# Attention with FFN on one core: the row maximum as two contraction rows, value products by region, block-diagonal Q written by DMA

## The chip, the cores and the metric

One core of one Trainium2 chip runs the whole program. The metric is the device time of one execution in microseconds (us); the kernel before took 542.28 us (median of three runs, 540.3 to 543.1). Engines work side by side and meet at semaphores: PE is TensorE (matmuls; PEld are its weight loads), DVE VectorE, ACT ScalarE, POOL GpSimd; SP issues nearly all DMAs of this program, in one in-order stream (SPq).

## The reference, cut to what matters

There are 8 batches of 128 tokens with 512 features, 16 heads, and 4 components per head of 8 values each.

```
x = x + xattn(layernorm(x), ctx, ctx)
x = x + ffn(layernorm(x))               # silu(x Wg^T) * (x Wu^T), then Wd^T; 1376 hidden columns
xattn: qh, kh, vh = interfere(proj(...))  as [b, head, token, d=8, m=4]
  scores[q, k, m] = sum_d qh[q, d, m] kh[k, d, m] / sqrt(8)     # one 128x128 square for each m
  weights = softmax over k;  out[q, d, m] = sum_k weights[q, k, m] vh[k, d, m];  out Wo^T + bo
```

All of it is in float32. The kernel splits most matmul operands into a high and a low part and multiplies high x high, high x low and low x high.

## The kernel before, in words

All engines walk one list of steps, g = -4, -3, ... (`plan()`). Steps 0 to 127 are the 128 pairs (batch, head), 16 steps to a batch. In a step TensorE does, in this order:

- the **A product** (L804) of head g: Q stacked (96 rows: 3 split parts x 8 values for each of 4 components) as weights times a block-diagonal K operand `Kbd` of 512 columns. DVE reduces its 128x512 result to 4 maxima per query (L642).
- the **jobs** placed at this step: projections (`product`, 12 matmuls of 512 columns, L774), transposes (4 matmuls), the output projection, and `shift`.
- the **B product** (L892) of head e = g - LAG_B, with LAG_B = 12: K stacked as weights times the block-diagonal Q operand `Qbd`. Then the **shift product** (L894) adds minus the maximum to the same PSUM bank: a selection matrix `sel` (64 rows) times `nmbd`, 512 columns. ACT takes the exponential of the sum into `PT` (L550).
- the **value products** (V, L911) of head g - 14: 8 records of 128x32 weights times 128 columns, a head in each step. Three heads fill a region of PSUM, which ACT copies to `reg` (L559) when the region is complete; there are 6 regions to a batch.

A and B have two PSUM banks each: A of head g waits until the maximum of head g-2 is taken, B of head e until the exponential of head e-2 is done. `Kbd` and `Qbd` hold 4 heads and are in two buffers each. GpSimd builds both (`spread`, L421): four masked copies of 4 heads each from `Kst` or `Qst`.

The maxima reach TensorE in halves of 8 heads: DVE splits them into `nm`, the `shift` job transposes them (L860), ACT makes `nmbd` of them in 4 masked copies (L528).

`Kst` and `Qst` of a batch come about in a `stack` job: 4 transposes (L857), high part by ACT, low part by DVE, three DMAs of 256 KB into the DRAM scratch `scr` (L332), SP waits until these have landed (`sp.wait_ge(stack_written...)`, L334), and then loads 768 KB back (L344). Because SP is in order, nothing behind that wait is issued before it ends. In batch b's 16 steps the jobs of the next batch stand at the steps (numbered 0 to 15 inside a batch) proj_k and xT 1, stack_k 3, proj_q 5, stack_q 8, proj_v 15; the results of earlier batches at norm_out_0 11, norm_out_1 15, oT 1, out 2, norm2 3 and x2T 6.

Around step 115 SP loads three blocks of FFN weights (`load_weights`, L308, L310; the third waits at L306 for the split of the first, which DVE does at step 120), and at step 129 the first half of the FFN input (`load_x2`, 2 x 1024 KB, L314) and a fourth block. The FFN itself (from some 365 us on) is not touched.

Of the kernel before, what the change touches and what calls it, by code (L numbers as in the profile page):

```python
# [22 lines left out]
LAG_B = 12  # L23
LAG_V = LAG_B + 2
HALF = H // 2
KST = 3
PTN = 3
# [8 lines left out]
def region_last(r):  # L36
# [8 lines left out]
RESULTS = dict(shift_0=9, shift_1=18,   # L45
               norm_out_0=27, norm_out_1=31, oT=33, out=34, norm2=35, x2T=38)
# [5 lines left out]
BLOCKS = dict(gate=(16, 20), up=(17, 22), split=25)  # L52


def plan():
# [17 lines left out]
    for b in range(B):  # L73
# [12 lines left out]
        place(t + RESULTS["shift_0"], "shift", b, 0)  # L86
        place(t + RESULTS["shift_1"], "shift", b, 1)
# [19 lines left out]
def build(nc, x, ctxT, Wq, Wk, Wv, WoT, bq, bk, bv, bo, mix, amp, WgT, WuT, WdT, out):  # L107
# [16 lines left out]
    with ExitStack() as ctx:  # L124
# [20 lines left out]
        Kst = [sb("Kst0", [ROWS, H, S], F32R)]  # L145
# [10 lines left out]
        Qbd = [sb(f"Qbd{i}", [ROWS, GH, M, S], F32R) for i in range(2)]  # L156
        Kst += [sb(f"Kst{i}", [ROWS, H, S], F32R) for i in range(1, KST)]
# [6 lines left out]
        selc = sb("selc", [64, HALF])  # L164
# [3 lines left out]
        mask64 = sb("mask64", [64, M])  # L168
        sel = sb("sel", [64, HALF, P], F32R)
# [15 lines left out]
        mx = sb("mx", [P, M, H])  # L185
        nm = sb("nm", [P, M, 2, HALF], F32R)
        nmbd = [sb(f"nmbd{i}", [64, M, S], F32R) for i in range(2)]
# [49 lines left out]
        x1_written = sem("x1_written")  # L237

# [9 lines left out]
        bd_built = [sem("kbd_built"), sem("qbd_built")]  # L248
# [37 lines left out]
        def _(sp):  # L286
# [30 lines left out]
            for g in steps:  # L317
                for j in at.get(g, []):
# [8 lines left out]
                    if j[0] == "stack":  # L327
                        w = j[1]
                        ended(sp, *j)
                        own = scr[w, b % 2]  # L330
                        for part, src in enumerate(((kqH, kqL, kqH), (kqH, kqH, kqL))[w]):
                            sp.dma_start(own[:, part].rearrange("m d h t -> (d h) m t"),  # L332
                                         src[w][:, :, :].bitcast(F32)).then_inc(stack_written[w], 16)
# [6 lines left out]
                        if b >= ring:  # L340

                            sp.wait_ge((b_ready, a_ready)[w], H * (b - ring + 1))
                            sp.wait_ge(bd_built[w], M * KB * (b - ring + 1))
                        sp.dma_start((Kst, Qst)[w][b % ring][:, :, :].rearrange("p h t -> p (h t)").bitcast(F32),  # L344
# [47 lines left out]
        def _(pool):  # L392
# [13 lines left out]
            def spread(w, q):  # L406

                b, u = q // KB, q % KB
                ring = (KST, 2)[w]
                pool.wait_ge(stack_in[w][b % ring], 16 * (b // ring + 1))  # L410

                since(pool, (a_ready, b_ready)[w], GH * (q - 1))
                st, bd = ((Kst, Kbd), (Qst, Qbd))[w]
                if (w, q) == (QW, 0):

                    ended(pool, "bias_out")
                    pool.wait_ge(wo_low, 1)
                if (w, q) == (KW, 0):
                    pool.wait_ge(dve_setup, 2)
                for m in range(M):  # L420
                    pool.tensor_scalar(bd[q % 2][:, :, m, :], st[b % ring][:, GH * u:GH * u + GH, :].bitcast(F32),  # L421
                                       mask96[:, m:m + 1], 1.0, ALU.mult, ALU.mult).then_inc(bd_built[w], 1)
# [10 lines left out]
            spread(KW, 0)  # L433
            for q in range(KB * (B + 2) + 2):
# [6 lines left out]
                if 0 <= q - 2 < KB * B:  # L441
                    spread(QW, q - 2)
                if q + 1 < KB * B:
                    spread(KW, q + 1)

        @block.scalar
        def _(act):
# [29 lines left out]
            for g in steps:  # L477
                for j in at.get(g, []):
# [42 lines left out]
                    if j[0] == "shift":  # L521
                        _, b, half = j
                        k = 2 * b + half
# [47 lines left out]
        def _(dve):  # L571
# [18 lines left out]
            def shift_masks():  # L590
                dve.tensor_reduce(mask64[:, :], ident[0:64, 0:64].rearrange("p (m j) -> p m j", m=M),
                                  AX.X, ALU.add).then_inc(dve_setup, 1)
                dve.tensor_reduce(selc[:, :], ident[0:64, 0:64].rearrange("p (j h) -> p h j", h=HALF),
                                  AX.X, ALU.add).then_inc(dve_setup, 1)
                dve.wait_ge(dve_setup, 4)
                dve.tensor_copy(sel[:, :, :], selc[:, :].unsqueeze(2).broadcast_to([64, HALF, P])
                                ).then_inc(dve_setup, 1)

# [39 lines left out]
            for g in steps:  # L638
                if 0 <= g < B * H:
                    b, h = divmod(g, H)  # L640
                    dve.wait_ge(a_ready, g + 1)
                    dve.tensor_reduce(mx[:, :, h], PS[:, g % 2, :].rearrange("p (m t) -> p m t", m=M),  # L642
                                      AX.X, ALU.max, negate=True).then_inc(max_ready, 1)
                for j in at.get(g, []):
# [94 lines left out]
                if 0 <= b < B and h in (HALF - 1, H - 1):  # L739
                    k = 2 * b + h // HALF  # L740
                    mine = mx[:, :, h + 1 - HALF:h + 1]
                    dve.wait_ge(max_ready, g + 1)
                    if k:
                        multiplied(dve, "shift", (k - 1) // 2, (k - 1) % 2)
                    dve.tensor_copy(nm[:, :, 0, :], mine).then_inc(nm_ready, 1)
                    dve.wait_ge(nm_ready, 2 * k + 1)
                    dve.tensor_tensor(nm[:, :, 1, :], mine, nm[:, :, 0, :].bitcast(F32), ALU.subtract
# [19 lines left out]
        def _(pe):  # L767
# [28 lines left out]
            for g in steps:  # L796
                if 0 <= g < B * H:
# [3 lines left out]
                    if h % GH == 0:  # L801
                        pe.wait_ge(bd_built[KW], M * (g // GH + 1))
# [4 lines left out]
                for j in at.get(g, []):  # L807
# [50 lines left out]
                    if j[0] == "shift":  # L858
                        pe.wait_ge(nm_ready, 2 * (2 * j[1] + j[2]) + 2)
                        last = pe.transpose(ps[0:64, 0:S], nm[:, :, :, :].rearrange("p m s h -> p (m s h)").bitcast(F32),  # L860
# [21 lines left out]
                if 0 <= e < B * H:  # L882
# [3 lines left out]
                    if h % GH == 0:  # L886
                        pe.wait_ge(bd_built[QW], M * (e // GH + 1))
                    if h % HALF == 0:
                        ended(pe, "shift", b, h // HALF)
                        pe.wait_ge(dve_setup, 5)  # L890
                    since(pe, exp_ready, e - 1)
                    pe.matmul(PS[:, 2 + e % 2, :], Kst[b % KST][:, h, :],  # L892
                              Qbd[e // GH % 2][:, h % GH].rearrange("p m t -> p (m t)"), start=True, stop=False)
# [3 lines left out]
                v = g - LAG_V  # L897
                if 0 <= v < B * H:
                    b, h = divmod(v, H)
                    r, i = divmod(h, PER)  # L900
                    rg = REG * b + r
                    if h == 0:
                        ended(pe, "proj", VW, b)
                    if rg < 2 and i == 0:

                        ended(pe, *order[max(n for n in range(first_jobs) if BANK[n] == 4 + rg)])
                    if i == 0:
                        since(pe, reg_ready, rg - 1)
                    pe.wait_ge(exp_ready, v + 1)
                    for m in range(M):  # L910
# [68 lines left out]
```

## Time and profile before

| | us |
|---|---|
| median of three runs | 542.28 |
| lowest, highest run | 540.3, 543.1 |
| span of the profiled execution | 540.6 |
| PE busy in the span | 509.9 (94%) |
| DVE busy | 278.8 (52%) |
| POOL busy | 194.3 (36%) |
| ACT busy | 189.1 (35%) |
| DMA, mean over the span | 110 GB/s |

The profile gives for its execution the span from first to last instruction; what lies around it is not listed apart. In the timeline a PE row's duration includes the time in which it overlaps its neighbours, so what a matmul costs is read from start to start. "Idle before" names the last releaser of a wait. A time "to landing" runs from the issue of a DMA until its semaphore.

### The profile page before, as it was taken

How to read it: one execution, taken by the hardware profiler on the slowest of the kernel's cores; microseconds unless marked ns; L12 is line 12 of the kernel's file. 1: busy time of each engine (PE TensorE's matmuls, PEld its weight loads, DVE VectorE, ACT ScalarE, POOL GpSimd, SP SyncE). 2: the span in 40 equal slices, each digit the busy share in tenths (PEclk: the TensorE clock that was granted, in tenths of full speed). 3: DMA queues.
4: the chain of work that ended last, by engine and by line, in shares of the span. 5: the costliest groups of instructions: out<-in, count | busy, mean ns of one | idle time of the engine just before them, and what ended most of it. 6: DMA issues, size and time to landing. Idle time of an engine off the chain costs nothing.

```text
span 540.6 us, 7992 instructions
## 1 busy us (share of the span) xinstructions
PE 509.9 (94%) x2940; PEld 348.8 (65%) x2940; DVE 278.8 (52%) x495; ACT 189.1 (35%) x405; POOL 194.3 (36%) x287
## 2 busy tenths in 40 slices
PE   4787779999999999999999999999999999999997
PEld 4774446465565565565664645478888878888885
DVE  3664824665656575666656487344454424222223
ACT  2341324534444445334345366513333311111110
POOL 3017553754846657656746585200000000000000
PEclk9898989999999999999999999999999999999999
DMA  7363633614706617426327057407525004000002
GB/s 232 138 186 87 173 101 86 175 52 136 196 21 176 157 41 202 109 78 184 91 85 209 20 161 267 118 21 255 160 72 149 32 1 149 8 0 1 1 1 78
DMA packets 65830, 59.58 MB, mean 110 GB/s; under 512 B 4896, under 2 KB 54048, under 8 KB 64256
## 3 DMA queue, kind: packets, MB, share of 16 engines
q1 hardware_dynamic: 65792, 59.07, 38.1%
q8 instruction: 24, 0.39, 0.3%
q14 instruction: 14, 0.11, 0.1%
HBM read 38.09 MB, written 20.97 MB: 109 GB/s over the span
## 4 chain that ended last, share of the span: by engine, by line
PE 83%; issue 5%; DMA 5%; DVE 3%; ACT 2%; SPq 1%; POOL 1%; POOLq 0%; ACTq 0%
PE PS L774 37%; PE PS L925 11%; PE PS L894 9%; PE PS L804 8%; PE PS L911 7%; PE PS L892 5%; DMA Qst<-stack_scratch 2%; DMA stack_scratch<-kqL 2%; PE PS L866 1%; PE PS L857 1%; PE PS L822 1%; DMA bcol<-in_bv_dram 1%; ACT reg L559 1%; DVE WL L602 1%; PE PS L874 1%
## 5 line engine op out<-in xcount | busy, mean ns | idle before, releaser
L421 POOL TENSOR_SCALAR Qbd<-Qst,mask 96x512 fp32r<-96x512 f32 x128 | 92.4, 736 | 67.5 <-PE PS L894 67.5
L642 DVE TENSOR_REDUCE mx<-PS 128x4 f32<-128x512 f32 x128 | 87.0, 688 | 41.4 <-PE PS L804 39.0
L550 ACT ACTIVATE PT<-PS 128x512 f32<-128x512 f32 x128 | 76.3, 596 | 76.8 <-PE PS L894 75.0
L421 POOL TENSOR_SCALAR Kbd<-Kst,mask 96x512 fp32r<-96x512 f32 x128 | 89.0, 710 | 30.9 <-DMA Kst<-stack_scratch 25.3
L804 PE MATMUL PS<-Kbd,Qst 96*128 96x512 f32 x128 | 63.5, 500 | 8.7 <-DMA Qst<-stack_scratch 6.1
L894 PE MATMUL PS<-nmbd,sel 64*128 64x512 f32 x128 | 63.6, 497 | 0.0
L892 PE MATMUL PS<-Qbd,Kst 96*128 96x512 f32 x128 | 55.8, 436 | 0.0
L911 PE MATMUL PS<-PT,Vpad 128*32 128x128 f32 x1024 | 54.5, 286 | 0.2 <-ACT PT L550 0.2
L894 PEld LDWEIGHTS PS<-nmbd,sel 64*128 64x128 f32 x128 | 23.5, 184 | 39.4 <-issue 39.4
L626 DVE SCALAR_TENSOR_TENSOR hu<-th,PS 128x512 f32<-128x512 f32 (+1 forms) x22 | 15.1, 686 | 62.4 <-ACT th L471 62.4
L804 PEld LDWEIGHTS PS<-Kbd,Qst 96*128 96x128 f32 x128 | 23.9, 188 | 34.7 <-issue 16.0
L911 PEld LDWEIGHTS PS<-PT,Vpad 128*32 128x32 f32 x1024 | 20.3, 108 | 31.1 <-issue 29.2
L471 ACT ACTIVATE th<-PS 128x512 f32<-128x512 f32 (+1 forms) x22 | 13.1, 597 | 68.5 <-PE PS L774 66.0
L458 ACT ACTIVATE hH<-hf 128x512 fp32r<-128x512 f32 (+1 forms) x22 | 13.9, 632 | 63.0 <-DVE hf L631 63.0
L774 PE MATMUL PS<-x2H,uH 128*128 128x512 f32 (+1 forms) x88 | 34.4, 391 | 0.0
L774 PE MATMUL PS<-x2H,gH 128*128 128x512 f32 (+1 forms) x88 | 34.4, 391 | 0.0
L774 PE MATMUL PS<-x2H,gL 128*128 128x512 f32 (+1 forms) x88 | 34.3, 390 | 0.0
L774 PE MATMUL PS<-x2L,uH 128*128 128x512 f32 (+1 forms) x88 | 34.3, 390 | 0.0
L774 PE MATMUL PS<-x2H,uL 128*128 128x512 f32 (+1 forms) x88 | 34.3, 390 | 0.0
L774 PE MATMUL PS<-x2L,gH 128*128 128x512 f32 (+1 forms) x88 | 34.3, 389 | 0.0
L925 PE MATMUL PS<-dH,hH 128*128 128x512 f32 (+1 forms) x88 | 34.3, 389 | 0.0
L925 PE MATMUL PS<-dL,hH 128*128 128x512 f32 (+1 forms) x88 | 34.3, 389 | 0.0
(111 smaller groups left out, 841.4 us busy)
## 6 DMA issues: line engine op xcount, KB each, us to landing
stack_scratch<-kqH SPq DMA_DIRECT2D x32, 256.0 KB, 2.8
Kst<-stack_scratch SPq DMA_DIRECT2D x8, 768.0 KB, 5.3
Qst<-stack_scratch SPq DMA_DIRECT2D x8, 768.0 KB, 5.8
stack_scratch<-kqL SPq DMA_DIRECT2D x16, 256.0 KB, 3.0
fin<-in_WgT_dram SPq DMA_DIRECT2D x10, 256.0 KB, 3.3
fin<-in_WuT_dram SPq DMA_DIRECT2D x10, 256.0 KB, 3.8
fin<-in_WdT_dram SPq DMA_DIRECT2D x10, 256.0 KB, 4.0
xin<-in_x_dram SPq DMA_DIRECT2D x8, 256.0 KB, 2.9
```

Source lines behind the costliest of these rows:

```text
L421: pool.tensor_scalar(bd[q % 2][:, :, m, :], st[b % ring][:, GH * u:GH * u + GH, :].bitcast(F32), mask96[:, m:m + 1], 1.0, ALU.mult, ALU.mu ...
L458: act.activation(hH[n % 2][0:mj, :], hf[0:mj, :], ACT.Copy).then_inc(hH_ready, 1)
L471: act.activation(th[0:mj, :], PS[0:mj, n % 2, :], ACT.Tanh, scale=0.5).then_inc(th_ready, 1)
L550: act.activation(PT[e % PTN][:, :, :], PS[:, 2 + e % 2, :].rearrange("p (m t) -> p m t", m=M), ACT.Exp, scale=DK ** -0.5).then_inc(exp_rea ...
L626: dve.scalar_tensor_tensor(out=hu[0:mj, :], in0=th[0:mj, :], scalar=1.0, in1=PS[0:mj, n % 2, :], op0=ALU.add, op1=ALU.mult).then_inc(hu_re ...
L642: dve.tensor_reduce(mx[:, :, h], PS[:, g % 2, :].rearrange("p (m t) -> p m t", m=M), AX.X, ALU.max, negate=True).then_inc(max_ready, 1)
L774: last = pe.matmul(out_, lhs(l, i), rhs(r, i), start=(k == 0), stop=(k == 3 * n - 1))
L804: pe.matmul(PS[:, g % 2, :], Qst[b % 2][:, h, :], Kbd[g // GH % 2][:, h % GH].rearrange("p m t -> p (m t)"), start=True, stop=True).then_i ...
L892: pe.matmul(PS[:, 2 + e % 2, :], Kst[b % KST][:, h, :], Qbd[e // GH % 2][:, h % GH].rearrange("p m t -> p (m t)"), start=True, stop=False)
L894: pe.matmul(PS[:, 2 + e % 2, :], sel[:, h % HALF, :], nmbd[e // HALF % 2][:, :, :].rearrange("p m t -> p (m t)"), start=False, stop=True). ...
L911: last = pe.matmul(PS[32 * m:32 * m + 32, 4 + rg % 2, 0:S], Vpad[b % 2][:, h, m, :], PT[v % PTN][:, m, :], start=(i == 0), stop=(h == regi ...
L925: last = pe.matmul(PS[:, 4 + t, :], a[n % 2][0:mj, t * S:t * S + S], c[j][0:mj, :], start=(j == 0 and k == 0), stop=(j == FB - 1 and k == 2))
```

## The change

- **Maximum as two contraction rows.** `Kst` gets two more rows of ones (98 in all), `Qbd` two more rows with the high and the low part of minus the maximum. The B product so contains the shift; the shift product, `sel`, `nmbd` and `mask64` go. The maxima go in groups of 4 heads: `shift` jobs at the steps 5, 9, 13 and 17 after a batch's first, ACT copies each transposed group once to `nmT`.
- **`Qbd` by DMA.** For each group of 4 heads SP issues 4 DMAs from the DRAM scratch (24 rows x 4 heads x 512 B = 48 KB each) onto the diagonal, and 2 DMAs of 8 KB for the two maximum rows. The rest of `Qbd` is set to zero once. GpSimd keeps only the K copies. The group for heads 4q to 4q+3 is issued at step 4q+6, ahead of that step's jobs, behind a wait for B of head 4q-5; B of head 4q stands at step 4q+10.
- **Value products by region.** The products of a region's three heads stand together at the step of its last head; `PT` has 6 buffers.
- LAG_B is 10, and the result jobs stand 2 steps earlier (first-half gate and up as well).

```diff
-LAG_B = 12
+LAG_B = 10
+GROUPS = H // 4
+BROWS = ROWS + 2
-PTN = 3
+PTN = 6
-RESULTS = dict(shift_0=9, shift_1=18,
-               norm_out_0=27, norm_out_1=31, oT=33, out=34, norm2=35, x2T=38)
+RESULTS = dict(shift=(5, 9, 13, 17),
+               norm_out_0=25, norm_out_1=29, oT=31, out=32, norm2=33, x2T=36)
-BLOCKS = dict(gate=(16, 20), up=(17, 22), split=25)
+BLOCKS = dict(gate=(14, 18), up=(15, 20), split=23)
 # SP
             for g in steps:
+                q, first = divmod(g - LAG_B, GH)
+                q += 1
+                if first == 0 and 0 <= q < KB * B:
+                    b, u = divmod(q, KB)
+                    since(sp, b_ready, GH * (q - 1))
+                    sp.wait_ge(stack_written[QW], 16 * PARTS * (b + 1))
+                    if q == 0:
+                        sp.wait_ge(qbd_zero, 2)
+                    for m in range(M):
+                        sp.dma_start(Qbd[q % 2][m * PARTS * DK:(m + 1) * PARTS * DK, :, m, :].bitcast(F32),
+                                     scr[QW, b % 2, m].rearrange("s d h t -> (s d) h t")[:, GH * u:GH * u + GH, :]
+                                     ).then_inc(qbd_in[q % 2], 16)
+                    ended(sp, "shift", b, u)
+                    for p in range(2):
+                        sp.dma_start(Qbd[q % 2][ROWS + p:ROWS + p + 1, :, :, :].rearrange("p h m t -> p (h m) t").bitcast(F32),
+                                     nmT[q % 2][GH * M * p:GH * M * (p + 1), :].bitcast(F32)).then_inc(qbd_in[q % 2], 16)
                 for j in at.get(g, []):
...
+                        if w == QW and b >= 2:
+                            for i in range(2):
+                                sp.wait_ge(qbd_in[i], 96 * 2 * (b - 1))
 # GpSimd
-                if 0 <= q - 2 < KB * B:
-                    spread(QW, q - 2)
                 if q + 1 < KB * B:
-                    spread(KW, q + 1)
+                    spread(q + 1)
+            spread(0)
+            ended(pool, "bias_out")
+            pool.wait_ge(wo_low, 1)
+            for z in Qbd:
+                pool.memset(z[0:ROWS, :, :, :].bitcast(F32), 0.0).then_inc(qbd_zero, 1)
+            pool.wait_ge(qbd_zero, 2)
+            for k in range(1, KST):
+                pool.memset(Kst[k][ROWS:BROWS, :, :].bitcast(F32), 1.0).then_inc(ones_set, 1)
 # ScalarE
-                        since(act, b_ready, HALF * (k - 1))
-                        for m in range(M):
-                            last = act.activation(nmbd[k % 2][:, m, :], ps[0:64, 0:S], ACT.Copy,
-                                                  scale=mask64[:, m:m + 1])
-                        last.then_inc(act_done, 1)
+                        since(act, b_ready, GH * (k - 2) + 1)
+                        high(nmT[k % 2][:, :], ps[0:2 * GH * M, 0:S])
 # TensorE
                     if h % GH == 0:
-                        pe.wait_ge(bd_built[QW], M * (e // GH + 1))
+                        pe.wait_ge(qbd_in[e // GH % 2], 96 * (e // GH // 2 + 1))
                     since(pe, exp_ready, e - 1)
                     pe.matmul(PS[:, 2 + e % 2, :], Kst[b % KST][:, h, :],
-                              Qbd[...], start=True, stop=False)
-                    pe.matmul(PS[:, 2 + e % 2, :], sel[:, h % HALF, :],
-                              nmbd[e // HALF % 2][:, :, :].rearrange("p m t -> p (m t)"),
-                              start=False, stop=True).then_inc(b_ready, 1)
+                              Qbd[...], start=True, stop=True).then_inc(b_ready, 1)
+                b, h = divmod(g - LAG_V, H)
+                if 0 <= b < B and h in [region_last(r) for r in range(REG)]:
+                    since(pe, reg_ready, rg - 1)
+                    for h in range(PER * r, region_last(r) + 1):
+                        v = H * b + h
+                        pe.wait_ge(exp_ready, v + 1)
+                        for m in range(M):
+                            last = pe.matmul(...)          # as before
```

## Rows read from the trace of the kernel before

**Rows 1.** The page, part 1: busy us (share of the span) and instructions.

```profile
PE 509.9 (94%) x2940; PEld 348.8 (65%) x2940; DVE 278.8 (52%) x495; ACT 189.1 (35%) x405; POOL 194.3 (36%) x287
```

**Rows 2.** Windows: stretch, us, busy by engine (count), PEclk, DMA share, GB/s.

```profile
223.27:261.18 37.91, 37.59 (x254) 22.46 (x253) 23.85 (x45) 16.68 (x39) 23.30 (x35) 1.00 0.45 122
365.60:540.60 175.00, 171.71 (x756) 140.28 (x755) 63.28 (x96) 38.61 (x67) 0.00 (x0) 1.00 0.23 70
```

**Rows 3.** Timeline of PE, one plain step: start, duration, line, product.

```profile
255.78 0.50 PE L804 MATMUL PS<-Kbd,Qst 96*128 96x512 f32 x1
256.12 0.40 PE L892 MATMUL PS<-Qbd,Kst 96*128 96x512 f32 x1
256.44 0.50 PE L894 MATMUL PS<-nmbd,sel 64*128 64x512 f32 x1
256.87 0.42 PE L911 MATMUL PS<-PT,Vpad 128*32 128x128 f32 x8
257.23 0.50 PE L804 MATMUL PS<-Kbd,Qst 96*128 96x512 f32 x1
```

**Rows 4.** Chain of waits, a projection; timeline, V of two heads in a row.

```profile
223.27 2.79 PE PS L774 x12
...
350.80 0.64 PE L911 MATMUL PS<-PT,Vpad 128*32 128x128 f32 x16
```

**Rows 5.** The page, part 5: GpSimd's Q copies and DVE's maxima.

```profile
L421 POOL TENSOR_SCALAR Qbd<-Qst,mask 96x512 fp32r<-96x512 f32 x128 | 92.4, 736 | 67.5 <-PE PS L894 67.5
L642 DVE TENSOR_REDUCE mx<-PS 128x4 f32<-128x512 f32 x128 | 87.0, 688 | 41.4 <-PE PS L804 39.0
```

**Rows 6.** Timeline of PE: the transposes of stack_k, then of stack_q.

```profile
238.19 0.60 PE L857 MATMUL PS<-ident,kq 128*128 128x128 f32 x4
...
249.02 0.60 PE L857 MATMUL PS<-ident,kq 128*128 128x128 f32 x4
```

**Rows 7.** Timeline of SP, the same batch: start and duration of each issue.

```profile
240.56 0.38 SPq L332 DMA_DIRECT2D stack_scratch<-kqH  x1
...
244.72 0.33 SPq L344 DMA_DIRECT2D Kst<-stack_scratch  x1
...
248.25 0.64 SPq L357 DMA_DIRECT2D x_scratch<-oTL  x1
251.00 1.76 SPq L332 DMA_DIRECT2D stack_scratch<-kqH  x2
...
255.62 0.33 SPq L344 DMA_DIRECT2D Qst<-stack_scratch  x1
```

**Rows 8.** DMA issues from 223 to 262 us: KB, median us to landing.

```profile
Qst<-stack_scratch SPq DMA_DIRECT2D x1, 768.0 KB, 5.5
...
x_scratch<-xres SPq DMA_DIRECT2D x1, 256.0 KB, 2.0
...
cin<-in_ctxT_dram SPq DMA_DIRECT2D x1, 256.0 KB, 6.0
```

**Rows 9.** Timeline of PE at the first batch's end; windows behind it.

```profile
75.88 0.56 PE L804 MATMUL PS<-Kbd,Qst 96*128 96x512 f32 x1 [3.85 <-DMA Qst<-stack_scratch]
...
80.00:82.00 2.00, 2.00 (x6) 1.61 (x5) 0.08 (x1) 0.00 (x0) 0.00 (x0) 0.50 0.00 0
82.00:84.00 2.00, 2.00 (x10) 1.55 (x9) 0.34 (x1) 0.00 (x0) 0.00 (x0) 0.75 0.00 0
```

**Rows 10.** Start: POOL clears Vpad, and builds K group 1.

```profile
1.45 3.55 POOL L399 MEMSET Vpad<- 128x2048 f32 x2
...
43.65 2.69 POOL L421 TENSOR_SCALAR Kbd<-Kst,mask 96x512 fp32r<-96x512 f32 x4
```

**Rows 11.** SP's loads for the FFN; landing in 325 to 345 us.

```profile
321.83 0.37 SPq L308 DMA_DIRECT2D fin<-in_WgT_dram  x1
...
332.81 2.06 SPq L310 DMA_DIRECT2D fin<-in_WdT_dram  x1
...
fin<-in_WdT_dram SPq DMA_DIRECT2D x1, 256.0 KB, 7.9
```

More of the change, by code:

```diff
@@ L85, in plan @@
         t += H
-        place(t + RESULTS["shift_0"], "shift", b, 0)
-        place(t + RESULTS["shift_1"], "shift", b, 1)
+        for u in range(GROUPS):
+            place(t + RESULTS["shift"][u], "shift", b, u)
         place(t + RESULTS["norm_out_0"], "norm_out", b, 0)
@@ L155, in build @@
         prep.close()
-        Qbd = [sb(f"Qbd{i}", [ROWS, GH, M, S], F32R) for i in range(2)]
-        Kst += [sb(f"Kst{i}", [ROWS, H, S], F32R) for i in range(1, KST)]
+        Qbd = [sb(f"Qbd{i}", [BROWS, GH, M, S], F32R) for i in range(2)]
+        Kst += [sb(f"Kst{i}", [BROWS, H, S], F32R) for i in range(1, KST)]
         Qst += [sb("Qst1", [ROWS, H, S], F32R)]
@@ L184, in build @@
         kqL = [sb(f"kqL{w}", [P, M, S], F32R) for w in range(2)]
-        mx = sb("mx", [P, M, H])
-        nm = sb("nm", [P, M, 2, HALF], F32R)
-        nmbd = [sb(f"nmbd{i}", [64, M, S], F32R) for i in range(2)]
+        mx = sb("mx", [P, H, M])
+        nm = sb("nm", [P, 2, GH, M], F32R)
+        nmT = [sb(f"nmT{i}", [2 * GH * M, S], F32R) for i in range(2)]
         prep = ExitStack()
@@ L237, in build @@
         x1_written = sem("x1_written")
+        qbd_in = [sem(f"qbd_in{i}") for i in range(2)]
+        qbd_zero = sem("qbd_zero")
+        ones_set = sem("ones_set")
         pool_setup, dve_setup, mixed, wide, wo_low = [
@@ L404, in _, with spread @@
                     pool.memset(v[:, i:H:PER, :, DK * PER + i], 1.0).then_inc(pool_setup, 1)
-            def spread(w, q):
+            pool.wait_ge(pool_setup, 11)
+            pool.memset(Kst[0][ROWS:BROWS, :, :].bitcast(F32), 1.0).then_inc(ones_set, 1)
+            pool.wait_ge(ones_set, 1)
+            def spread(q):
                 b, u = q // KB, q % KB
[L409 to L418, printed above, removed]
+                pool.wait_ge(stack_in[KW][b % KST], 16 * (b // KST + 1))
+                since(pool, a_ready, GH * (q - 1))
+                if q == 0:
                     pool.wait_ge(dve_setup, 2)
                 for m in range(M):
-                    pool.tensor_scalar(bd[q % 2][:, :, m, :], st[b % ring][:, GH * u:GH * u + GH, :].bitcast(F32),
-                                       mask96[:, m:m + 1], 1.0, ALU.mult, ALU.mult).then_inc(bd_built[w], 1)
+                    pool.tensor_scalar(Kbd[q % 2][:, :, m, :], Kst[b % KST][0:ROWS, GH * u:GH * u + GH, :].bitcast(F32),
+                                       mask96[:, m:m + 1], 1.0, ALU.mult, ALU.mult).then_inc(kbd_built, 1)
             def power(b):
@@ L801, in _ @@
                     if h % GH == 0:
[L802 removed]
+                        pe.wait_ge(kbd_built, M * (g // GH + 1))
                     since(pe, max_ready, g - 1)
@@ L886, in _ @@
                     if h % GH == 0:
[L887 to L890 removed]
+                        pe.wait_ge(qbd_in[e // GH % 2], 96 * (e // GH // 2 + 1))
+                    if h == 0:
+                        pe.wait_ge(ones_set, min(b + 1, KST))
                     since(pe, exp_ready, e - 1)
                     pe.matmul(PS[:, 2 + e % 2, :], Kst[b % KST][:, h, :],
[L893 removed]
@@ L894, in _ @@
-                    pe.matmul(PS[:, 2 + e % 2, :], sel[:, h % HALF, :],
-                              nmbd[e // HALF % 2][:, :, :].rearrange("p m t -> p (m t)"),
-                              start=False, stop=True).then_inc(b_ready, 1)
[L897 to L900, printed above, removed]
+                              Qbd[e // GH % 2][:, h % GH].rearrange("p m t -> p (m t)"),
+                              start=True, stop=True).then_inc(b_ready, 1)
@@ L909, in _ @@
-                    pe.wait_ge(exp_ready, v + 1)
-                    for m in range(M):
-                        last = pe.matmul(PS[32 * m:32 * m + 32, 4 + rg % 2, 0:S], Vpad[b % 2][:, h, m, :],
-                                         PT[v % PTN][:, m, :], start=(i == 0), stop=(h == region_last(r)),
-                                         tile_position=(0, 32 * m))
-                    last.then_inc(v_ready, 1)
+                    since(pe, reg_ready, rg - 1)
[3 more added lines that the diff above has]
+                        for m in range(M):
+                            last = pe.matmul(PS[32 * m:32 * m + 32, 4 + rg % 2, 0:S], Vpad[b % 2][:, h, m, :],
+                                             PT[v % PTN][:, m, :], start=(h % PER == 0), stop=(h == region_last(r)),
+                                             tile_position=(0, 32 * m))
+                        last.then_inc(v_ready, 1)
```

52 lines of the change are left out of this document (19 added, 33 removed).

## The prediction

> **What bounds the kernel now.** I read the page first: TensorE is busy 94% of the span, every other engine at most 52% [rows 1]. Then the windows: from 109 us on the batches repeat every 37.91 us, and in such a period TensorE is busy 37.59 us at full clock, DVE 23.85, POOL 23.30, ACT 16.68; the FFN takes the last 175 us and isn't touched [rows 2]. So between 47 and 365 us TensorE's own sequence sets the time, and the timeline says what it is made of. A plain step goes from A to A in 1.45 us: A to B 0.34, B to shift 0.32, shift to V 0.43, V to A 0.36 [rows 3]. A projection of 12 products of the same 512 columns takes 2.79 us, 0.23 each [rows 4]. So each product streams in 0.23 us, and what is above that (0.1 to 0.2) stands where the tile's shape changes: to the 64 rows of the shift, to the 32 columns of V, and back. V of two heads in a row lasts 0.64 us where one lasts 0.42, so a further head costs 0.22 [rows 3, 4]. GpSimd's 128 Q copies (92.4 us) waited 67.5 us for TensorE: they hold nobody up, and their going is worth nothing by itself [rows 5].
>
> **The change, TensorE's part.** Shift products and per-head V go. A step without V is A and B, 2 x 0.23 = 0.46. A step with a region of three heads is A 0.34, B 0.23 + 0.1 for the change of tile, V 0.36 + 2 x 0.22 = 0.80, together 1.5; with one head 1.1. A batch has 10, 5 and 1 of them: 4.6 + 7.5 + 1.1 = 13.2 us where 16 x 1.45 = 23.2 stood. Two more shift transposes cost 0.3. TensorE's work per batch falls from 37.9 to some 28.2 us. The two extra contraction rows stream with the same 512 columns; I take nothing for them (between 0 and 0.1 each). If TensorE stayed the bound, the six whole periods would give 58 us, and with start and tail about 75.
>
> **DVE.** A maximum takes 0.69 us [rows 5], more than a bare step's 0.46, and A of head g waits for that of head g-2. Six steps without a projection (9 to 14) need 6 x 0.69 + 3.4 (norm_out, statistics, splitting the maxima) = 7.5 us on DVE and some 6.5 on TensorE. With the two-deep banks that costs 1 us there, 0.8 behind `out` at step 1 (norm2 and the scaling of x stand ahead of the xT transposes). ACT's 16.68 us lose a little; neither decides.
>
> **SP and the DMAs, where I see the new bound.** A Qbd group is issued by the same in-order stream that waits for the stacks to land. Clock zero: the transposes of stack_k, step 3.
> - K: from transposes (238.19) to the load of Kst (244.72) it took 6.5 us, to the second issue behind it (oTL, 248.25) more [rows 6, 7]. After: DVE's part done at 2.0, three writes and their landing 4.2, Kst issue at 6.2, oTH and oTL until 7.8, then the group of step 6: 6 issues of 0.5, until 10.9. It lands at 12.9 by its last issue and the 2.0 us of the shortest landing [rows 8], at 14 if it stands behind Kst and oT in the queues. I take 13.5.
> - TensorE meets step 8's transposes at zero + 0.35 + 1.2 (steps 3, 4) + 1.7 (V, x2T) + 3.3 (shift, proj_q) + 1.6 = 8.2; in the trace these five steps took 10.8 [rows 6]. B of step 10 would be due at 10.7 and waits until 13.5.
> - Q: the low part is ready at 10.1, SP free at 10.9, writes until 12.5, landed between 15.1 (2.6 behind the last issue) and 16.7 (queued behind the oT and Qbd data): 16.0. Alone it was 4.6 us from 251.00 to 255.62 [rows 7]. Then Qst, 768 KB, lands in 5.5, and a DMA issued right behind it lands 6.0 after its own issue instead of 2 to 3 [rows 8]. The group of step 10 stands behind it: its four blocks have landed some 0.9 behind Qst, its last row by issue at 3.4 + 2.0 = 5.4. So 16.0 + 6.4 = 22.4 for B of step 14, which TensorE reaches at 13.5 + 4.4 = 17.9. It stands still for 4.5 us.
> - From that B to the next zero TensorE is the bound: V 0.8, step 15 with oT and proj_v 4.1, step 0 with `out` 3.3, step 1 with proj_k and xT 4.6, V, steps 2 and 3: 13.7, + 0.8 of DVE = 14.5.
>
> Period: 22.4 + 14.5 = **36.9 us** against 37.9. Of 9.7 us saved on TensorE's list about 8 come back as waits (DVE, 2.8 at step 10, 4.5 at step 14). Ends: if nothing queues, stack_q takes 1.9 + 4.2 + 5.4 behind its transposes: 8.2 + 11.5 + 13.7 = 33.4; if everything does, 24 + 15 = 39.
>
> The Trainium skill speaks against these small transfers: DMA: Bandwidth & Descriptors, Rules for kernel authors, says to coalesce, as under 64 KB one pays mostly overhead. Its section on why a DMA increments its semaphore by 16 adds that a DMA uses the largest count up to 16 of engines that divides its outermost dimension, so 24 rows would run on 12. No run here shows either yet; by it the four blocks' data would take a third longer, an estimate of 0.9 instead of 0.7 us.
>
> **TensorE's clock.** At the first batch's end TensorE waited 3.85 us for Qst and resumed at a granted clock of 0.5 (1.2 GHz), which lasted until about 82.6 us, 6.7 us of full work that 3.3 would have done [rows 9]. The 4.5 us wait at step 14 falls just ahead of the stretch in which TensorE has no slack. I take the clock to fall in most batches and to cost 1.7 us on average (0 to 3.3). Period with it: 38.6.
>
> **Start.** POOL now clears both Qbd and sets ones ahead of K group 1: 4 memsets of the size that took 1.8 us each [rows 10], 7.2 us, which I put from about 45.4 to 52.6, then group 1 until 55.9 instead of 46.3: A of head 4 comes 1.9 us later. Behind it the stack of batch 1: groups 0 and 1 are issued ahead of its Q writes, 2.3 us later for Qst[1]. The idle TensorE of 72 to 76 us hides none of that: +4.2. The first stretch to step 32 is a period without `out`, oT and x2T: -0.8.
>
> **Last batch and tail.** In steps 112 to 127 nothing is stacked; TensorE's list shrinks by 9.7. But SP's third block of weights waits for the split at step 120 (in the trace it was issued at 321.83) [rows 11], and the group of step 118 now stands behind that wait, three issues and 768 KB: it lands 7 to 9 us after B of step 122 would be due. Net +1. The group of step 130 stands behind load_x2 and the fourth block, 2.75 MB: the last of these was issued 2.9 us behind the first (329.94) and landed 7.9 after its own issue [rows 11], so 11 us later, some 6.5 beyond what the steps 129 to 134 leave. Against 12 heads' shift products and the LAG shorter by 2: net -1. The clock after these two waits: +2.
>
> **Sum.** 540.6 + 4.2 - 0.8 + 5 x (36.9 - 37.9) + 1 - 1 = 539.0 without clock falls; with them 6 x 1.7 + 2 = 12.2 more, 551.2. The median of the runs lies 1.7 above the profiled span, and from the first sum's side some waits may come out shorter; I forecast **549**.
>
> **Rivals.**
> - *A. TensorE keeps the bound* (Qbd comes in time). For it: SP idles most of a period, DMAs are busy 45% [rows 2]. Against it: the order of the stream above, in which only 11.5 us of minimum stand behind stack_q, and TensorE has 6.5 to 7 for them. The six periods at 28.2 + 2 to 3 of DVE: about 490 to 500. Chance 0.10.
> - *B. The chain is there, but near its short end and without clock falls* (period 34 to 36.9): 6 x 0 to -3.5, so 518 to 540. For it: every queueing term is an estimate; the last landing doesn't have to lie behind Qst's. Chance 0.27.
> - *C, my forecast: the chain with the clock falling at step 14*, 540 to 562. It ends slower than before, by one mechanism: the wait at step 14. It decides from the point where that wait is long enough to halve the clock ahead of proj_v; 3.85 us were enough once. Chance 0.50.
> - *D. Queueing everywhere*: the group of step 6 late by more than 4 us too, so that the clock falls twice, and SP's issues held up (two of them took 1.76 us together behind oT [rows 7]): period 40 to 42, 560 to 575. Chance 0.13.
> - *E, the other side of C: the POOL engine*. It loses 92.4 us, so no gain or loss comes from it beyond the start; that would show as waits for Kbd. I give it nothing of its own.
>
> About 0.5% (2.7 us) is what a measurement of this kernel tells from no change: 539.6 to 545. Faster: A, B and the lower edge of C, 0.38. Within: 0.12. Slower: 0.50. The range 514 to 564 leaves out A and the upper part of D; C's own range is 540 to 562.
>
> **What would show it.** In the timeline of a middle batch: B at step 14 (head 4 of a batch) idle for 3 to 6 us behind a Qbd DMA, a shorter such wait at head 0, and nearly none at heads 8 and 12; A to B 0.23 to 0.34 in steps without V; PEclk 0.5 in the windows behind the long wait; in the last batch one wait of over 5 us behind the weights' loads and one behind x2. If the page shows TensorE over 90% busy up to the FFN and a period near 30 us, the step on SP's order is wrong; if the waits are there and PEclk stays 1.0, only the clock's term is.

## The result: 7% slower, and the profile after

| | us |
|---|---|
| after: median of four runs (lowest, highest) | 579.25 (577.58, 580.73) |
| before beside it (lowest, highest) | 541.29 (537.65, 543.1) |
| ratio, with its 95% interval | 1.0706 [1.0651, 1.076] |
| span of the profiled execution: before, after | 540.6, 577.4 |

I had forecast 549 and a range of 514 to 564. Slower is right, and so is the place of the waits inside a batch; the size is not: the profiled execution lost 36.8 us where my sum gave 10.6. Experiments 3, 5 and 9 have one run each that lies over 1.5% above their fastest; the medians below contain it, the ratios do not, and the profile of experiment 5 is of such a run.

The page of the kernel after: part 1, the lines PE and PEclk of part 2, from part 5 GpSimd's K copies and the group of B (L904).

```profile
PE 481.0 (83%) x2828; PEld 356.8 (62%) x2828; DVE 284.4 (49%) x524; ACT 174.9 (30%) x373; POOL 110.0 (19%) x164
...
PE   4877579698697797787886866659999999999997
...
PEclk9996779689699599598697785959999999999999
...
L441 POOL TENSOR_SCALAR Kbd<-Kst,mask 96x512 fp32r<-96x512 f32 x128 | 87.4, 699 | 160.6 <-PE PS L817 141.2
...
L904 PE MATMUL PS<-Qbd,Kst 98*128 98x512 f32 x128 | 66.7, 524 | 45.7 <-DMA Qbd<-nmT 22.5
```

TensorE was busy 94% of the span [rows 1]; now it is 83%, in a span 37 us longer. Up to the FFN its line has few nines, and the granted clock is at 5 to 8 tenths again and again. B alone waited 45.7 us. GpSimd is nearly free, as intended, and waits for TensorE.

The same by windows: one period of a batch (from one xT transpose to the next), from batch 7's xT transposes to the FFN, and the FFN. Columns as in [rows 2].

```profile
199.89:241.11 41.22, 33.99 (x240) 23.35 (x239) 24.85 (x48) 14.79 (x35) 11.86 (x20) 0.83 0.52 136
...
292.47:402.30 109.83, 78.17 (x595) 53.19 (x595) 54.02 (x105) 39.19 (x89) 17.78 (x27) 0.78 0.43 124
...
402.30:577.30 175.00, 171.78 (x757) 140.36 (x755) 63.31 (x96) 38.61 (x67) 0.00 (x0) 1.00 0.22 70
```

A period takes 41.2 us where it took 37.91 [rows 2]; DMAs are busy 52% of it. The FFN takes its 175 us as before. Taking the times of the xT transposes as marks (before 83.46 for batch 2, 269.90 for batch 7, FFN from 365.6; after 89.24, 292.47, 402.3), the loss lies so:

| stretch | before | after | difference | forecast, clock included |
|---|---|---|---|---|
| start to batch 2's xT | 83.46 | 89.24 | +5.8 | +5.1 |
| five periods | 186.4 | 203.2 | +16.8 | +3.5 |
| batch 7's xT to the FFN | 95.7 | 109.8 | +14.1 | +2.0 |

A middle batch in the timeline of TensorE, after. Zero is the transposes of stack_k.

```profile
213.22 0.60 PE L870 MATMUL PS<-ident,kq 128*128 128x128 f32 x4
...
217.53 0.50 PE L787 MATMUL PS<-WH,xTH 128*128 128x512 f32 x1 [0.84 <-DVE oTL L616]
...
220.40 0.40 PE L904 MATMUL PS<-Qbd,Kst 98*128 98x512 f32 x1
220.63 0.40 PE L817 MATMUL PS<-Kbd,Qst 96*128 96x512 f32 x1
...
223.05 0.60 PE L870 MATMUL PS<-ident,kq 128*128 128x128 f32 x4
...
228.03 0.47 PE L904 MATMUL PS<-Qbd,Kst 98*128 98x512 f32 x1 [1.74 <-issue]
228.43 0.86 PE L921 MATMUL PS<-PT,Vpad 128*32 128x128 f32 x24
229.22 0.80 PE L817 MATMUL PS<-Kbd,Qst 96*128 96x512 f32 x1
...
237.30 0.79 PE L904 MATMUL PS<-Qbd,Kst 98*128 98x512 f32 x1 [2.44 <-DMA Qbd<-nmT]
238.02 1.51 PE L921 MATMUL PS<-PT,Vpad 128*32 128x128 f32 x24
...
242.19 0.63 PE L787 MATMUL PS<-WH,cH 128*128 128x512 f32 x1
...
254.33 0.60 PE L870 MATMUL PS<-ident,kq 128*128 128x128 f32 x4
```

And the in-order issues of SP in it:

```profile
219.56 0.33 SPq L367 DMA_DIRECT2D Kst<-stack_scratch  x1
219.93 0.58 SPq L380 DMA_DIRECT2D x_scratch<-oTH  x1
220.89 0.58 SPq L380 DMA_DIRECT2D x_scratch<-oTL  x1
221.59 2.67 SPq L329 DMA_DIRECT2D Qbd<-stack_scratch  x4
224.30 1.21 SPq L334 DMA_DIRECT2D Qbd<-nmT  x2
225.61 1.07 SPq L354 DMA_DIRECT2D stack_scratch<-kqH  x2
226.73 0.54 SPq L354 DMA_DIRECT2D stack_scratch<-kqL  x1
229.91 0.34 SPq L367 DMA_DIRECT2D Qst<-stack_scratch  x1
230.35 1.59 SPq L329 DMA_DIRECT2D Qbd<-stack_scratch  x4
231.99 1.14 SPq L334 DMA_DIRECT2D Qbd<-nmT  x2
```

The two blocked B products are those of head 0 (228.03) and head 4 (237.30). Both stand behind a Qbd group that SP could issue only after a stack's writes had landed: 221.59 behind Kst (219.56), 230.35 behind Qst (229.91). From 229.22 to 242.2 products follow each other at 0.43 us and more, not 0.23: the clock fell right behind the first wait, and the second wait fell into the slow stretch.

### The profile page after: what moved, and what is told of

Read it like the earlier page. It is cut to its first block, busy times and chain, and to the rows that moved or that the text cites. A ratio compares the mean times of both kernels' runs of the same rounds, so it can differ in the third digit from the quotient of the medians.

```text
span 577.4 us, 7879 instructions
## 1 busy us (share of the span) xinstructions
PE 481.0 (83%) x2828; PEld 356.8 (62%) x2828; DVE 284.4 (49%) x524; ACT 174.9 (30%) x373; POOL 110.0 (19%) x164
## 4 chain that ended last, share of the span: by engine, by line
PE 55%; DMA 13%; issue 11%; SPq 8%; DVE 8%; ACT 3%; POOLq 0%; POOL 0%; ACTq 0%; DVEq 0%
PE PS L787 32%; PE PS L934 10%; DMA Qbd<-nmT 5%; DMA stack_scratch<-kqL 4%; SPq L329 4%; PE PS L921 3%; PE PS L817 3%; PE PS L904 3%; SPq L334 2%; DVE mx L656 2%; SPq L354 1%; DVE nm L760 1%; DMA stack_scratch<-kqH 1%; PE PS L883 1%; DMA Qst<-stack_scratch 1%
## 5 line engine op out<-in xcount | busy, mean ns | idle before, releaser
L441 POOL TENSOR_SCALAR Kbd<-Kst,mask 96x512 fp32r<-96x512 f32 x128 | 87.4, 699 | 160.6 <-PE PS L817 141.2
L656 DVE TENSOR_REDUCE mx<-PS 128x4 f32<-128x512 f32 x128 | 85.7, 684 | 63.9 <-PE PS L817 62.9
L904 PE MATMUL PS<-Qbd,Kst 98*128 98x512 f32 x128 | 66.7, 524 | 45.7 <-DMA Qbd<-nmT 22.5
L817 PE MATMUL PS<-Kbd,Qst 96*128 96x512 f32 x128 | 66.7, 528 | 6.3 <-DMA Qst<-stack_scratch 4.1
L904 PEld LDWEIGHTS PS<-Qbd,Kst 98*128 98x128 f32 x128 | 29.0, 228 | 59.7 <-DMA Qbd<-nmT 27.1
L921 PE MATMUL PS<-PT,Vpad 128*32 128x128 f32 x1024 | 47.1, 325 | 0.0
L817 PEld LDWEIGHTS PS<-Kbd,Qst 96*128 96x128 f32 x128 | 28.8, 227 | 24.8 <-issue 10.1
L921 PEld LDWEIGHTS PS<-PT,Vpad 128*32 128x32 f32 x1024 | 30.1, 126 | 17.8 <-issue 17.0
L787 PE MATMUL PS<-WH,cH 128*128 128x512 f32 x64 | 31.9, 498 | 4.8 <-DVE xres L737 2.4
L934 PE MATMUL PS<-dH,hL 128*128 128x512 f32 (+1 forms) x88 | 34.2, 389 | 0.0
```

The costliest lines, as they stand in the source:

```text
L441: pool.tensor_scalar(Kbd[q % 2][:, :, m, :], Kst[b % KST][0:ROWS, GH * u:GH * u + GH, :].bitcast(F32), mask96[:, m:m + 1], 1.0, ALU.mult, ...
L656: dve.tensor_reduce(mx[:, h, :], PS[:, g % 2, :].rearrange("p (m t) -> p m t", m=M), AX.X, ALU.max, negate=True).then_inc(max_ready, 1)
L787: last = pe.matmul(out_, lhs(l, i), rhs(r, i), start=(k == 0), stop=(k == 3 * n - 1))
L817: pe.matmul(PS[:, g % 2, :], Qst[b % 2][:, h, :], Kbd[g // GH % 2][:, h % GH].rearrange("p m t -> p (m t)"), start=True, stop=True).then_i ...
L904: pe.matmul(PS[:, 2 + e % 2, :], Kst[b % KST][:, h, :], Qbd[e // GH % 2][:, h % GH].rearrange("p m t -> p (m t)"), start=True, stop=True). ...
L921: last = pe.matmul(PS[32 * m:32 * m + 32, 4 + rg % 2, 0:S], Vpad[b % 2][:, h, m, :], PT[v % PTN][:, m, :], start=(h % PER == 0), stop=(h = ...
```

## The experiments

Each run has its own ratio to the kernel before on its chip; differences between runs are given in per cent of it, with 1% = 5.4 us.

**1. Q copies back to GpSimd, the two row DMAs left in SP's order.**

```
-  sp.wait_ge(stack_written[QW] ...)                                   # SP
-  for m in range(M): sp.dma_start(Qbd[...block m...], scr[...])        # SP, 4 blocks
+  spread_q(q): pool.wait_ge(stack_in[QW]...); 4 x pool.tensor_scalar(Qbd <- Qst, mask96)
```

> The changed kernel with Qbd's 96 rows copied by GpSimd again (4 masked copies per group from Qst); only the two maximum rows still come by 2 DMAs of 8 KB in SP's order. Theory O (the order of SP's stream makes the waits: the group of step 10 stands behind the stack's landing and the load of Qst, whatever it carries): the rows are as late as the blocks were, the wait at step 14 stays at 2 to 5 us, the period falls from 41 to 38 to 39.5, the whole to 560 to 570 us. Rival N (the number and bytes of the small DMAs make them): the waits go, period 30 to 32, whole 500 to 515 us.

561.34, ratio 1.0373 [1.0297, 1.0448]: 3.3% better than the kernel after, still slower than before. Only 2 x 8 KB go by DMA, and B still waits for them:

```profile
216.65 0.47 PE L906 MATMUL PS<-Qbd,Kst 98*128 98x512 f32 x1 [1.02 <-issue]
...
225.02 0.79 PE L906 MATMUL PS<-Qbd,Kst 98*128 98x512 f32 x1 [3.49 <-DMA Qbd<-nmT]
```

SP issued those rows at 219.25, behind the wait for the Q stack (Qst at 218.82), and they landed behind its 768 KB. More than half of the loss so stays without the blocks. B's waits add up to 45.8 us in the span, against 45.7 in the kernel after: the copies shortened none of that. The granted clock did better (0.915 in the mean against 0.876; in the batch shown it is 1.00 until the second wait). That the waits come from where the stream lets a small DMA go is what experiments 2 and 7 show.

**2. The wait for a stack and its load put behind the next Qbd group** (all six DMAs stay).

```
-  writes; sp.wait_ge(stack_written); sp.dma_start(Kst or Qst <- scr)     # at the job's step
+  writes; held.append((w, b))     # load_back(w, b) right behind the next Qbd group
```

> The changed kernel with one thing moved: after a stack's three writes SP goes on, and the wait for their landing with the 768 KB load back stands behind the next Qbd group. The same DMAs, bytes and issues. Theory O: both waits per batch (heads 0 and 4) fall under 1 us, the clock stays up, period 31 to 34, whole 515 to 530 us. Rival N (number and bytes, contention in the DMA queues): waits only move, period 38 or more, whole over 555 us.

548.96, ratio 1.0159 [1.0092, 1.0226]: 5.5% (30 us) better, between what the two theories had wanted. The wait at head 0 is gone (its B at 211.82 waits for nothing); the one at head 4 is 1.83:

```profile
218.45 0.49 PE L916 MATMUL PS<-Qbd,Kst 98*128 98x512 f32 x1 [1.83 <-DMA Qbd<-nmT]
```

with four blocks issued at 212.46, behind three writes of 256 KB, taking SP 3.32 us where 1.6 is usual:

```profile
206.53 1.56 SPq L347 DMA_DIRECT2D Qbd<-stack_scratch  x4
...
212.46 3.32 SPq L347 DMA_DIRECT2D Qbd<-stack_scratch  x4
```

**3. TensorE kept busy ahead of the two waits** with 6 and 10 extra products whose result nobody uses.

```
+  if h in (0, GH) and 1 <= b:
+      for _ in range((6, 10)[h // GH]): pe.matmul(PS[:, 2 + e % 2, :], WH..., start=True, stop=True)
```

> The changed kernel with idle time filled: ahead of the wait for Qbd of heads 0 and 4 of batches 1 to 7 TensorE runs 6 and 10 more products of 512 columns (0.23 us each) into the bank that the real product then overwrites. The DMA chain is untouched. If the granted clock costs what the windows say (0.83 in a period of 41 us, some 4 us per period), the clock stays near 1.0, the period falls to 37 to 38.5 and the whole to 550 to 560 us. If the low clock is only idle time seen otherwise and hides in the waits, the time stays within 3 us of 579.

576.33 (573.07 to 585.74), ratio 1.065 [1.0559, 1.074]: not to be told from the kernel after, and far from the 550 to 560 of the clock theory. The profile tells more than the time. Two periods ran at full clock:

```profile
155.66:193.80 38.14, 32.95 (x258) 23.56 (x262) 24.59 (x48) 14.77 (x35) 11.91 (x18) 1.00 0.53 146
193.80:232.61 38.81, 32.95 (x258) 23.55 (x262) 24.57 (x48) 14.76 (x35) 11.91 (x18) 1.00 0.54 145
```

and took 38.1 and 38.8 us against 41.2; in the next two the clock was 0.96 on average and they took 39.9 and 40.8. So where the filling kept the clock, the period was 2.4 to 3.1 us shorter (the filling's own products count against that, if anything); the waits themselves stay. Of the 6.0 us between the profiled spans (577.4 and 571.4) the five periods gave 8.2, and the start and the tail took back 1.4 and 0.8. So the filling kept the clock in some periods only, and the two waits of the last batch stayed (4.10 and 9.47 us). Why it failed in the others is not settled.

**4. FFN loads later** (third weights block at step 123, x2 and the fourth at 131).

```
-  place(WEIGHTS["load"], "ffw_load", j)      ; place(t + 1, "x2_load", 0); place(t + 1, "ffw_load", EARLY)
+  place(WEIGHTS["load"] if j < 2 else 123, ...) ; place(t + 3, "x2_load", 0); place(t + 3, "ffw_load", EARLY)
```

> The changed kernel with the FFN loads taken out of the way of the last groups: the third block of weights at step 123 instead of 115, x2 and the fourth block at step 131, behind the group of step 130. Theory: the waits of 5.9 us (head 4 of the last batch) and 8.5 us (head 12) fall under 2 us and the whole by 10 to 16 us, to 563 to 569. Rival: the FFN's own start then waits for x2 and gives it back, within 3 us of 579.

563.56, ratio 1.044 [1.0376, 1.0504]: 2.7% better, as expected. In the kernel after, B of heads 0 and 12 of the last batch (steps 122 and 134; the expectation calls the first head 4) had stood so:

```profile
350.73 0.76 PE L904 MATMUL PS<-Qbd,Kst 98*128 98x512 f32 x1 [5.94 <-issue]
...
380.87 1.22 PE L904 MATMUL PS<-Qbd,Kst 98*128 98x512 f32 x2 [8.48 <-DMA Qbd<-nmT]
```

In the run with later loads no B waits 2 us or more there, and the stretch from batch 7's xT to the FFN takes 95.8 us, where it took 109.8, and 95.7 before the change.

**5 and 6. Both order edits together**, once with GpSimd's copies, once with all six DMAs.

```
e5 = e1 + e2's load_back + e4's steps
e6 = after + e2's load_back + e4's steps
```

> Three edits on the changed kernel together: GpSimd copies Q again, the load back of a stack stands behind the next group, and the FFN loads stand behind the last groups. Theory O (order, and now nothing left in front of the rows): period 33 to 35 us, whole 510 to 525 us, faster than before. Rival N (bytes and contention in the queues hold the rows up wherever they stand): no better than the sum of what the single edits gave, period over 36, whole over 530 us.

> The changed kernel, Qbd by DMA, with the two edits of order alone (load back behind the group, FFN loads behind the last groups). If the costs add: 549 less the 15 us of the tail, 530 to 538 us, about the time of before. If only order counted, and not the number and bytes of the small DMAs, it comes near the kernel with GpSimd copies (510 to 525).

510.76, ratio 0.9411 [0.9336, 0.9487], and 534.0, ratio 0.9871 [0.9831, 0.9911]. The edits add up: 1.0706 - 0.055 - 0.027 = 0.989 against 0.987. With the order mended the change is 1.3% faster than before, and the DMA blocks still cost 4.6%, 25 us, over the copies. In experiment 6 B's waits still add up to 19.0 us in the span, 14.7 of them for the rows of Qbd; in experiment 7 below all of them are 8.3.

**7. Rows issued by ScalarE, copies by GpSimd**, SP's own order untouched.

```
-  sp.dma_start(Qbd[q % 2][ROWS + p ...], nmT ...)
+  act.dma_start(Qbd[q % 2][ROWS + p ...], nmT ...)     # ACT's stream, right behind the exponential of the step of its nmT copy
```

> GpSimd copies Q, and the two DMAs of the maximum rows are issued by ScalarE right behind the step's exponential, so nothing of Qbd stands in SP's stream; SP's order is else as in the changed kernel. Theory O: no wait for Qbd rows over 1 us, clock 1.0, period 31 to 33 us, whole 495 to 512 us. Rival N (the rows wait in the DMA engines behind Qst and the weights, from whichever queue): waits of 2 us or more stay at head 4, whole over 525 us.

516.46, ratio 0.9543 [0.95, 0.9586], a little above the 495 to 512 expected. Against experiment 1 one thing differs, the engine that issues 64 small DMAs (and they go one step earlier), and it is worth 8.3%, 45 us. The Trainium skill (Trainium Kernel Development and Optimization, Key Constraints) says that issuing from several engines only saves the sequencer's issue time. Here that is not what was gained: SP had idle time to issue in, and a period went from 38.95 to 33.5 us (mean of five) and the stretch from batch 7's xT to the FFN from 106.1 to 90.0. What the move saved is standing in one stream with other transfers' landings: the rows no longer wait behind them, and SP's own transfers no longer wait behind the maxima. No run separates these two, nor the step.

**8. Value products a head per step again** (on top of 7), **and 12. with 4's later loads too.**

```
-  for h in range(PER * r, region_last(r) + 1): for m in range(M): pe.matmul(V of head h)   # at the region's last head
+  for m in range(M): pe.matmul(V of head v)                                              # every step
```

> The kernel with ScalarE issuing the rows, and the value products one head in each step again instead of by region. With TensorE (or TensorE and DVE) as the bound, 10 changes of tile more per batch at 0.1 to 0.3 us each make it 8 to 20 us slower than the kernel by region; if DVE sets the steps, it costs under 5 us.

> The best kernel so far (maximum rows issued by ScalarE, GpSimd copies of Q, value products by head, 510.6 us) with the FFN loads also later, as in the tail experiment. No group of Qbd stands behind them any more, so the tail's gain of 14 us must not come again: within 3 us of 510.6. If it gains 8 us or more, the loads cost something else than SP's order.

510.58, ratio 0.9447 [0.939, 0.9504], and 512.48, ratio 0.948 [0.943, 0.953]. I had expected V by head to be slower; it is V by region that costs, about 1% here (the intervals of 7 and 8 just touch). Two periods of 7, then one of 8:

```profile
149.23:182.20 32.97, 28.87 (x239) 20.53 (x239) 24.72 (x48) 14.83 (x35) 23.03 (x34) 1.00 0.53 147
182.20:217.15 34.95, 30.29 (x240) 21.20 (x239) 25.12 (x48) 14.83 (x35) 23.08 (x34) 0.95 0.50 138
```

```profile
148.56:182.19 33.63, 31.70 (x239) 19.59 (x239) 24.66 (x48) 15.26 (x35) 23.15 (x34) 1.00 0.52 144
```

By region TensorE has 2.8 us less to do in a period and gains 0.66 of them at full clock; the rest is idle time, and in the next period the clock averaged 0.95 and more than that was lost again. That the clock's falls are the whole 1% is not shown: the profiled spans of 7 and 8 lie only 1.9 us apart. The FFN loads' place is worth nothing once no Qbd DMA stands behind them (12 against 8).

**9 and 10. The blocks off SP too**: by GpSimd (rows by ScalarE), and all six by ScalarE.

```
e9:  pool.dma_start(Qbd[...block m...], scr[...]) x4 per group, in place of the four tensor_scalar
e10: act.wait_ge(stack_written[QW] ...); act.dma_start(...) x4, then the two rows
```

> The changed kernel with all six DMAs of a Qbd group kept, but none in SP's stream: GpSimd issues the four blocks of 48 KB, ScalarE the two maximum rows. Theory O (the order of SP's stream): waits of Qbd under 1 us, period 33 to 35, whole 512 to 525 us, near the kernel with GpSimd copies (516). Rival N (the blocks' transfers are slow or are held up in the DMA engines behind Qst): 2 us or more at head 4 stay, whole over 530 us.

> The same six DMAs, all issued by ScalarE behind the exponential of the step. SP's stream is free of them; ScalarE gives 3 us of issues per group, 12 of a period, beside 15 us of work. Theory O: well under the changed kernel's 577, 520 to 540 us, dearer than with GpSimd by what the exponentials wait for the issues. Rival N: over 545 us.

540.33, ratio 0.9987 [0.9948, 1.0026]. Against the kernel after, with the same six DMAs per group, that is 7.2%, 39 us, better: the plainest measure of SP's order. But free of it the blocks are still 4.4%, 24 us, dearer than the copies (7): the time is rival N's, over 530, though no B waits 1 us in the five periods. Of the 23.6 us between the profiled spans 3.2 lie ahead of batch 2's xT (82.44 in 7, 85.63 in 9), 10.0 in five periods and 10.4 behind them, where one B waited 5.66 us for blocks beside the FFN's loads (1.30 in 7). In the periods it is not B that waits any more; it is the transpose of the maxima, for DVE (13.2 us in the span, 5.0 in 7):

```profile
197.30 0.27 PE L879 MATMUL PS<-ident,nm 128*32 128x128 f32 x1 [1.11 <-DVE nm L766]
```

DVE's cast of 128x16 maxima took 503 ns in the mean against 288 in experiment 7. Its rows and GpSimd's in 9:

```profile
195.10 1.40 DVE L764 CAST nm<-mx 128x16 fp32r<-128x16 f32 x1
203.41 0.17 DVE L764 CAST nm<-mx 128x16 fp32r<-128x16 f32 x1
210.31 2.30 DVE L764 CAST nm<-mx 128x16 fp32r<-128x16 f32 x1
```

```profile
194.44 2.69 POOL L425 TENSOR_SCALAR Kbd<-Kst,mask 96x512 fp32r<-96x512 f32 x4
...
209.89 2.69 POOL L425 TENSOR_SCALAR Kbd<-Kst,mask 96x512 fp32r<-96x512 f32 x4
```

The cast of 203.41 meets no GpSimd copy and takes 0.17; the one of 210.31 ends (212.61) with the last of GpSimd's four copies (212.58). The Trainium skill (SBUF — State Buffer, SBUF: two separate sides) says that GpSimd and a VectorE operation that takes both ports lock each other out for a whole instruction. The trace agrees in part: 2.30 is more than one copy's 0.67, and other casts that overlap a copy still take 0.17, in 9 and in 7. That the blocks, by moving GpSimd's K copies in time, put them onto the casts is read from these rows; no run was made for it alone, and it does not make up all of the 10 us.

574.39, ratio 1.065 [1.0582, 1.0718] with all six by ScalarE, far above the order theory's 520 to 540 and inside rival N's range (over 545), for another reason than slow transfers. ScalarE's own stream, the exponentials between the DMAs:

```profile
222.68 0.60 ACT L556 ACTIVATE PT<-PS 128x512 f32<-128x512 f32 x1 [3.84 <-PE PS L902]
222.74 2.69 ACTq L566 DMA_DIRECT2D Qbd<-stack_scratch  x4
225.47 1.48 ACTq L571 DMA_DIRECT2D Qbd<-nmT  x2
...
227.22 1.08 ACT L556 ACTIVATE PT<-PS 128x512 f32<-128x512 f32 x2
```

From 222.74 to 226.95 ScalarE issues, and the next two exponentials stand behind it. In this kernel B waited 20.9 us for `PT`, and 15.5 for Qbd. It is the fault of the kernel after on another engine: work that others wait for stands behind DMA issues in an in-order stream.

**11. The kernel after with V a head per step.** The edit is that of 8.

> The changed kernel with only the value products put back to one head in each step. If the wait for Qbd sets the period, TensorE's longer list costs nothing but fills idle time; with the clock falling less often it gains: 565 to 577 us. If grouping by region was worth its 0.2 to 0.3 us per head even here, it gets slower: 585 or more.

579.67, ratio 1.0721 [1.0665, 1.0777]: the same as the kernel after; my two expectations lay to either side. While Qbd sets the period, V's order is worth nothing. (V by region on the kernel before alone was not tried.)

## Why the prediction came out too low

Clock zero is 213.22 in the timeline shown above.

| step | forecast | measured |
|---|---|---|
| V of three heads; A after B in a bare step | 0.80; 0.23 | 0.79 (228.43 to 229.22); 0.23 |
| transposes of stack_q | 8.2 | 9.8 |
| B of head 0; its wait | 13.5; 2.8 | 14.8; 1.7 |
| issue of Qst | 16.0 | 16.7 |
| B of head 4; its wait | 22.4; 4.5 | 24.1; 2.4 |
| from there to the next zero | 14.5 | 17.0 |
| period without clock falls | 36.9 | 38.1, 38.8 (experiment 3) |
| the clock, per period | 1.7 | 2.4 to 3.1 (experiment 3) |
| period | 38.6 | 41.1 |
| two waits in the last batch: at heads 0 and 12 | 7 to 9; 6.5 | 5.9; 8.5 |
| the same, net of what TensorE saved | 0, and 2 for the clock | 14.1 |

*SP's order is the new bound.* Right, and shown: with the same six DMAs, letting the group go ahead of the wait gained 5.5% (experiment 2), and taking all six out of SP's stream 7.2% (9); without the blocks, taking the two rows out gained 8.3% (7 over 1). Both waits stood where I had put them, and heads 8 and 12 of a middle batch had none. Experiment 1's 3.3% is not the order's: off SP, or in its mended order, the blocks cost 4.4 to 4.6% more than the copies (9 over 7, 6 over 5). My sum has no term for that, and only a part of it is explained.

*The period.* The chain itself was 1.2 to 1.9 us short. Behind Qst I took 6.4 us until the group is usable and it took 7.4; the last row landed 4.2 us behind its issue's end (233.13 to 237.30), where I had put 3. The transposes of stack_q came 1.6 later, with a wait of 0.84 for DVE in the steps before them. The waits came out shorter than forecast since TensorE arrived later: it ran at half clock toward the second.

*The clock.* Here a step failed. I let it fall at head 4 only, at a wait of 4.5 us, because a 3.85 us wait had done so before [rows 9]. It fell at head 0 already, after waits of 0.96 (for DVE) and 1.74 us with 1.2 us between them, and stayed at half for about 13 us. Most of that passed while TensorE would have waited anyway; the products from 238.0 to 242.6 did not, and they took some 2.3 us longer.

*The tail* is the other step that failed, with the five periods the largest part of the error. I saw both waits, their sizes and their causes (the loads' order, by experiment 4), but set them off against the 9.7 us that TensorE saves in the last batch and the work it saves behind it. In this kernel nothing of that credit came: in experiment 4, with the two waits gone, the stretch takes 95.8 us, against 95.7 before, at a clock of 0.82 against 1.00, and TensorE still stands 3.2 us for ScalarE's copy of a region. So the two waits cost their 14 us whole. Even in experiment 8, where B waits 1.9 us at most there, the stretch gained only 6.1 us (95.7 to 89.6).

*The start* came out near, +5.8 against 5.1, but by luck. Batch 1's xT came 1.6 us earlier than before (52.01 against 53.65), and from it to batch 2's xT it took 7.4 us longer (37.23 against 29.81). In that stretch stands a wait that my sum has not, the first B of all for its Qbd group, which SP issued behind batch 1's Kst:

```profile
69.52 0.77 PE L904 MATMUL PS<-Qbd,Kst 98*128 98x512 f32 x1 [6.16 <-issue]
```

*Rival A* (490 to 500, if Qbd comes in time) is what experiments 5, 7 and 8 came near to, at 511 to 516: periods of 32.7 to 35.2, not 31, as TensorE still idles 4.1 us in a period of 7 where I had put 2 to 3 for DVE, and the clock cost more. *Rival D*, to which I gave 0.13, has the period that came about (40 to 42) and the clock down from head 0 on, though not for its reason: the first group was late by 1.7 us, not by more than 4. SP's issues were held up as it said (four in 2.67 us), and its 560 to 575 still lacked the tail.

| part of the change, by comparison of ratios | us |
|---|---|
| contraction rows with LAG_B 10, GpSimd copies, rows by ScalarE, V by head (8) | -30 |
| V by region on top (8 to 7) | +5 |
| the two rows in SP's order (7 to 1) | +45 |
| Q blocks by DMA in SP's order (1 to after) | +18 |

These are steps of one chain, so they sum to the whole, +38; in another order the parts would differ (the blocks cost 24 us off SP). The contraction rows alone, on the kernel before, were not tried. The versions of experiments 5 and 8 beat both kernels, at 511 us.

## What to carry to other kernels

Before a DMA is added to an engine's stream, read that stream's timeline: whatever waits there for a landing is now ahead of the new DMA, and the new DMA delays whatever follows. A shorter list on the engine that bounds the kernel gives a period that the next chain sets: 33 us at best here, where the list alone says 28. Cost short waits that lie close together with the clock's fall, and a wait in the last batch without setting savings of the same stretch against it.

## What the runs showed of the hardware that I had not expected

- The granted clock fell to its 1.2 GHz level after two waits of 0.96 and 1.74 us with two products and short transposes between them (after, 224 to 230 us), not only after one of 3.85 [rows 9].
- SP's issue of four 48 KB DMAs takes 1.6 us in most groups. The one of each period that stands behind two or three transfers of 256 KB took 2.17 to 3.32 (after and experiment 2); right behind one load of 768 KB it took 1.59. GpSimd's took 2.4 (experiment 9).
- An 8 KB DMA issued by ScalarE landed in 3.2 us in the median (experiment 7); behind a 768 KB load on SP the last one landed 4.2 us after its issue had ended (after, 237.30).
- A cast of 128x16 by VectorE takes 0.17 us with no GpSimd copy beside it, and between 0.17 and 2.30 where one overlaps it (experiment 9).
